# Forming the sums of fields and squares in 64 by 64 tiles, and making the last chunk ready in two halves

**Profile.** The page is one execution under the profiler, slowest core; times in us unless marked ns, Lnnn a source line. Parts: engine busy times, 40 slices in busy tenths (PEclk is TensorE's granted clock), DMA queues, the critical chain, the costliest instruction groups (busy, mean ns, idle before and its releaser), DMA issues.

```text
span 193.3 us, 7990 instructions
## 1 busy us (share of the span) xinstructions
PE 179.6 (93%) x3438; PEld 153.7 (80%) x3438; DVE 134.8 (70%) x445; ACT 117.1 (61%) x321; POOL 127.8 (66%) x150
## 2 busy tenths in 40 slices
PE   1799999964799999999999999999999999999895
PEld 1455555353688999999999899999999999998794
DVE  6620799999999999996839673929691929596200
ACT  2236787975380978794739562919580947585521
POOL 2877788788777777777777777777777777710000
PEclk9999999999669999999999999999999999999978
DMA  4999200000000000000000100100011100000000
GB/s 134 271 239 247 57 10 12 17 7 15 11 16 15 17 17 17 17 16 14 17 17 15 22 14 17 15 16 14 17 17 17 19 15 15 17 12 3 3 3 0
DMA packets 12487, 6.95 MB, mean 36 GB/s; under 512 B 3346, under 2 KB 12178, under 8 KB 12452
## 3 DMA queue, kind: packets, MB, share of 16 engines
q1 hardware_dynamic: 8356, 4.33, 9.8%
q0 software_dynamic: 4096, 2.11, 6.4%
HBM read 6.43 MB, written 0.00 MB: 33 GB/s over the span
## 4 chain that ended last, share of the span: by engine, by line
PE 69%; DVE 17%; DMA 4%; POOL 4%; ACT 3%; issue 3%; DVEq 0%
PE psum L639 67%; DVE moved_near L388 6%; DMA rows<-in_rows,idx 4%; POOL rows L304 4%; PE psum L685 2%; DVE moved_far L364 2%; DVE pairs L442 2%; DVE moved_far L376 1%; DVE pairs L447 1%; ACT w_sb L532 1%; DVE w_sb L462 1%; ACT blocks L518 1%; DVE stems L430 1%; ACT near_first L539 1%; DVE moved_square L411 1%
## 5 line engine op out<-in xcount | busy, mean ns | idle before, releaser
L304 POOL DMA_INDIRECT rows<-in_rows,idx x128 | 126.6, 989 | 41.4 <-issue 38.7
L639 PE MATMUL psum<-blocks,pairs 64*64 64x64 f32 (+1 forms) x1536 | 37.5, 226 | 3.1 <-DVE w_space L458 2.7
L639 PEld LDWEIGHTS psum<-blocks,pairs 64*64 64x64 f32 (+1 forms) x1536 | 34.0, 139 | 8.0 <-issue 7.0
L518 ACT COPY blocks<-stems 32x256 f32<-32x256 f32 x64 | 25.5, 399 | 0.6
L639 PE MATMUL psum<-w_rest,w_sb 128*128 128x400 f32 x64 | 23.6, 533 | 1.0 <-DVE w_rest L331 1.0
L442 DVE TENSOR_TENSOR pairs<-psum,stems 128x224 f32<-128x224 f32 (+6 forms) x112 | 23.9, 283 | 0.5
L532 ACT COPY left_space<-psum 32x128 f32<-32x128 f32 x64 | 16.5, 258 | 10.1 <-PE psum L639 9.4
L639 PEld LDWEIGHTS psum<-w_rest,w_sb 128*128 128x128 f32 x64 | 12.9, 204 | 11.5 <-issue 2.5
L532 ACT COPY w_sb<-psum 32x128 f32<-32x128 f32 x64 | 16.5, 258 | 7.8 <-PE psum L639 7.1
L447 DVE TENSOR_TENSOR pairs<-psum,stems 128x512 f32<-128x512 f32 x32 | 20.5, 681 | 0.0
L639 PE MATMUL psum<-left_space,top 128*128 128x128 f32 (+1 forms) x144 | 20.2, 296 | 0.2 <-ACT left_space L631 0.2
(11 more groups left out here) (81 smaller groups left out, 226.0 us busy)
## 6 DMA issues: line engine op xcount, KB each, us to landing
w_sb<-in_L_rec_W SPq DMA_DIRECT2D x4, 512.0 KB, 7.1
rows<-in_rows,idx POOLq DMA_INDIRECT x128, 2.4
top<-in_W_top SPq DMA_DIRECT2D x2, 512.0 KB
w_space<-in_L_rec_W SPq DMA_DIRECT2D x2, 256.0 KB, 3.4
w_sb<-in_L_rec_W SPq DMA_DIRECT2D x4, 128.0 KB, 6.4
ids_sb<-in_ids SPq DMA_DIRECT2D x1, 64.0 KB, 1.8
dense<-in_dense_ctx SPq DMA_DIRECT2D x1, 32.0 KB, 4.1
top_ctx<-in_W_top SPq DMA_DIRECT2D x1, 32.0 KB
```

The source lines that it names most:

```text
L304: pool.indirect_dma_start(rows[:, c % CT, j * D:(j + 1) * D], None, table, bass.IndirectOffsetOnAxis(idx[:, g:g + 1], 0)).then_inc(gathere ...
L518: last = nc.scalar.copy(blocks[own, slot, :, q, :], fields[own, :, :])
L639: return nc.tensor.matmul(*args, **kw)
```

**Starting point.**

| | before |
|---|---|
| median of three runs, us | 195.29 (193.78 to 195.32) |
| profiled execution, us | 195.11 |
| its span from first to last instruction, us | 193.3 |
| TensorE matmul busy | 179.6 us, 93% |
| TensorE weight load busy (overlaps) | 153.7 us, 80% |
| VectorE busy | 134.8 us, 70% |
| ScalarE busy | 117.1 us, 61% |
| GpSimd busy | 127.8 us, 66% |
| gathers, GpSimd | 128 of 989 ns |
| gathers issued in each 10 us from 70 to 170 us | 8 |
| mean granted TensorE clock | 0.973 |
| chain that ended last | TensorE 69%, VectorE 17%, DMA 4%, GpSimd 4%, ScalarE 3%, issue 3% |

**Task.**

```python
e = stack([tbl_f[ids[:, f]] for f in range(32)], axis=1)       # 512 x 32 x 32
x = e; res = []
for W in (W0, W1):                                             # 1024 x 128, 4096 x 128
    z = einsum('bhd,bmd->bhmd', e, x).reshape(b, 32 * x.shape[1], 32)
    x = einsum('bpd,pj->bjd', z, W)
    res.append(x)
out = sum(concatenate(res, axis=1), axis=-1)                   # 512 x 256
h = maximum(concatenate([out, dense_ctx], axis=1) @ W_top1 + b_top1, 0)
h = maximum(h @ W_top2 + b_top2, 0)
y = h @ W_top3                                                 # 512 x 1
```

**Change tried.** The sums of fields and squares, formed by 128 by 64 tiles with 128 columns between the far pairs and the near pairs, are formed by 64 by 64 tiles with 64 columns, ahead of the far pairs; two PSUM banks are shared by them and the far pairs, half a bank each. One semaphore now tells that both are formed. VectorE makes the far products before the near products, with a semaphore of their own. Squares are saved first, then fields, and the far sums after both; the sums with the weights follow that order. For the first two chunks ScalarE saves the fields. The last chunk is turned, multiplied, copied to blocks and formed in two parts of four groups, the second with its own gather semaphore. LATE falls from 7 to 6, tower step 0 goes ahead of the sums of its turn, and the last add_parts goes behind the dense part of the last tower step.

```diff
+        WIDE_COL = BANK // 2
-        far_bank = psum[:, 2, :].rearrange("p (x h) -> p h x", h=HALF)
-        wide_bank = psum[:, 3, :].rearrange("p (x r f) -> p r f x", r=F // F4, f=F4)
+        far_bank = psum[:, 2:4, 0:WIDE_COL].rearrange("p b (x h) -> p h b x", h=HALF)
+        wide_bank = psum[:, 2:4, WIDE_COL:BANK].rearrange("p r (n q k f) -> p k f n r q", q=TWO, k=F // F4, f=F4)
+        def side_of(sums, side):
+            return sums.rearrange("p f (n s r q) -> p s f n r q", s=QPC, r=2, q=TWO)[:, side]
...
-        LATE = 7
+        LATE = 6
+        FIELDS_BY_ACT = 2
+        def parts_of(c):
+            if c < NC - 1:
+                return [(c, 0, GC)]
+            return [(c, 0, QUAD), (c + 1, QUAD, GC)]
...
             def save_far(c):
...
                 dve.wait_ge(far_formed, c + 1)
-                nc.vector.tensor_copy(chunk_of(far_t, c), far_bank).then_inc(far_saved, 1)
-                dve.wait_ge(wide_formed, c + 1)
-                for side in range(QPC):
...
+                if c >= FIELDS_BY_ACT:
+                    for side in range(QPC):
+                        fields = side_of(chunk_of(field_t, c), side)
+                        for k in range(F // F4):
+                            last = nc.vector.tensor_copy(fields[k * F:(k + 1) * F],
+                                                         wide_bank[side * SIDE:side * SIDE + F, k])
+                    last.then_inc(fields_saved, 1)
+                dve.wait_ge(squares_saved, c + 1)
+                if c < FIELDS_BY_ACT:
+                    dve.wait_ge(fields_saved, c + 1)
+                nc.vector.tensor_copy(chunk_of(far_t, c).rearrange("p h (b x) -> p h b x", b=2), far_bank
+                                      ).then_inc(far_saved, 1)
...
             def form_chunk(c):
-                pe.wait_ge(blocks_ready, c + 1)
-                pe.wait_ge(products_ready, c + 1)
...
-                for n in range(QUAD):
-                    for side in range(QPC):
-                        g = side * QUAD + n
-                        last = mm(psum[side * SIDE:(side + 1) * SIDE, 3, n * P:(n + 1) * P], stems[:, slot, g, :],
-                                  blocks[:, slot, g, :, :].rearrange("p q h -> p (q h)"), start=True, stop=True)
-                last.then_inc(wide_formed, 1)
...
+                for part, first, end in parts_of(c):
+                    pe.wait_ge(blocks_ready, part + 1)
+                    if c and not first:
+                        pe.wait_ge(fields_saved, c)
+                        pe.wait_ge(squares_saved, c)
+                        pe.wait_ge(far_saved, c)
+                    for g in range(first, end):
+                        n, side = divmod(g, QPC)
                         for r, own in enumerate(halves):
+                            mm(psum[halves[side], 2 + r, WIDE_COL + n * SIDE:WIDE_COL + (n + 1) * SIDE],
+                               stems[own, slot, g, :],
+                               blocks[own, slot, g, r * TWO:(r + 1) * TWO, :].rearrange("p q h -> p (q h)"),
+                               start=True, stop=True, tile_position=(own.start, halves[side].start))
+                    pe.wait_ge(far_products_ready, part + 1)
...
+                    if end == GC:
+                        last.then_inc(far_formed, 1)
+                    pe.wait_ge(products_ready, part + 1)
+                    if c and not first:
+                        pe.wait_ge(near_saved, c * 2)
...
+                    if end == GC:
+                        last.then_inc(near_formed, 1)
...
-                    pe.wait_ge(far_saved, c + 1)
-                    sum_terms(1, far_t, v_far, 0)
-                    pe.wait_ge(fields_saved, c + 1)
-                    sum_terms(0, field_t, w0_sb, HALF)
-                    pe.wait_ge(squares_saved, c + 1)
-                    sum_terms(1, square_t, v_square, HALF + F4)
+                    pe.wait_ge(squares_saved, c + 1)
+                    sum_terms(1, square_t, v_square, 0)
+                    pe.wait_ge(fields_saved, c + 1)
+                    sum_terms(0, field_t, w0_sb, SQUARED)
+                    pe.wait_ge(far_saved, c + 1)
+                    sum_terms(1, far_t, v_far, SQUARED + F4)
```

More of the change, by code:

```diff
@@ L186, in build @@
         blocks_ready = sem("blocks_ready")
+        far_products_ready = sem("far_products_ready")
         products_ready = sem("products_ready")
+        gathered_last = sem("gathered_last")
         w0_turned = sem("w0_turned")
@@ L210, in build @@
         far_formed = sem("far_formed")
-        wide_formed = sem("wide_formed")
         near_formed = sem("near_formed")
@@ L305, in _ @@
                                             bass.IndirectOffsetOnAxis(idx[:, g:g + 1], 0)
-                                            ).then_inc(gathered[c % CT], 16)
+                                            ).then_inc(gathered_last if c == NC - 1 and j >= QUAD
+                                                       else gathered[c % CT], 16)
         @block.vector
@@ L421, in add_moved, with turn_rows @@
                 nc.vector.tensor_tensor(v, v, psum[:, v_bank(NEAR_AT + k), :], ALU.add).then_inc(v_added, 1)
-            def turn_rows(c):
-                dve.wait_ge(gathered[c % CT], (c // CT + 1) * GC * 16)
-                if c >= SLOTS:
+            def turn_rows(c, first, end):
+                if end < GC:
+                    dve.wait_ge(gathered[c % CT], (c // CT * GC + end) * 16)
+                elif first:
+                    dve.wait_ge(gathered_last, (end - first) * 16)
+                else:
+                    dve.wait_ge(gathered[c % CT], (c // CT + 1) * GC * 16)
+                if c >= SLOTS and not first:
                     dve.wait_ge(products_ready, c - SLOTS + 1)
@@ L429, in turn_rows, with form_products @@
                     dve.wait_ge(near_formed, c - SLOTS + 1)
[L430 to L444, removed]
+                own = rows[:, c % CT, first * D:end * D]
+                nc.vector.transpose(stems[:, c % SLOTS, first:end, 0:F], own).then_inc(stems_ready, 1)
+                nc.vector.transpose(turned[c % SLOTS][:, first * F:end * F], own).then_inc(rows_turned, 1)
+            def form_products(c, n, first, end):
+                dve.wait_ge(rows_turned, n + 1)
+                dve.wait_ge(stems_ready, n + 1)
+                own = pairs[:, c % SLOTS, first:end, :]
+                by_quarter = turned[c % SLOTS][:, first * F:end * F].rearrange("p (g u f) -> p g u f", u=4, f=F4)
+                fields = stems[:, c % SLOTS, first:end, 0:F].rearrange("p g (u f) -> p g u f", u=4)
+                shape = [P, end - first, F4, F4]
                 for half in range(2):
@@ L450, in form_products, with prepare @@
                         fields[:, :, 2 * half + 1, :].unsqueeze(2).to_broadcast(shape), ALU.mult)
+                last.then_inc(far_products_ready, 1)
+                for s in range(1, F4):
+                    m, start = F4 - s, near_row(s, 0, 0)
+                    last = nc.vector.tensor_tensor(own[:, :, start:start + 4 * m].rearrange("p g (u i) -> p g u i", u=4),
+                                                   by_quarter[:, :, :, 0:m], fields[:, :, :, s:F4], ALU.mult)
                 last.then_inc(products_ready, 1)
+            def prepare(c):
+                for n, first, end in parts_of(c):
+                    turn_rows(c, first, end)
+                    form_products(c, n, first, end)
             def save_far(c):
@@ L457, in save_far @@
                 dve.wait_ge(far_formed, c + 1)
-                nc.vector.tensor_copy(chunk_of(far_t, c), far_bank).then_inc(far_saved, 1)
-                dve.wait_ge(wide_formed, c + 1)
-                for side in range(QPC):
[L461 to L468, removed]
+                if c >= FIELDS_BY_ACT:
[10 more added lines that the diff above has]
+                                      ).then_inc(far_saved, 1)
+            prepare(0)
             dve.wait_ge(near_cleared, 1)
@@ L474, in _ @@
             form_moved_near_squares().then_inc(moved_near_ready, 1)
-            turn_rows(1)
-            form_products(1)
+            prepare(1)
             dve.wait_ge(left_saved, F // 2 * 3 // 4)
@@ L485, in _ @@
             save_far(0)
-            turn_rows(2)
-            form_products(2)
+            prepare(2)
             save_far(1)
@@ L493, in _ @@
                     save_far(c - 1)
-                turn_rows(c)
-                form_products(c)
+                prepare(c)
                 if c < LATE:
@@ L502, in form_blocks @@
             def form_blocks(c):
-                act.wait_ge(stems_ready, c + 1)
-                if c >= SLOTS:
-                    act.wait_ge(near_formed, c - SLOTS + 1)
                 slot = c % SLOTS
[L508 to L515, removed]
-                    yield
[L517 to L520, removed]
+                for n, first, end in parts_of(c):
+                    act.wait_ge(stems_ready, n + 1)
```

(79 more changed lines are left out.)

**Forecast.** TensorE and GpSimd's gathers were both to limit the kernel at its end; the tiles' gain would mostly become waiting, so only the tail's 2.4 us came off 195.3 us, giving 192.9 us, range 191.0 to 195.2.

**Outcome.** Slower: a run takes 2.7% more time than it did.

The change made the kernel slower: 199.75 us median of four runs (198.31 to 200.99), beside 194.53 us for the kernel before (193.75 to 195.32). The ratio is 1.0266, with a 95% interval of 1.0176 to 1.0356. The profiled execution took 200.99 us, the longest of the four, with a span of 199.2 us, 5.9 us more than before; the medians lie 5.2 us apart.

What follows compares the result with a forecast made beforehand.

Steps and rivals of the forecast that it cites:

- the tiles: Sums of fields and squares: 0.58 us instead of 1.08, about 6 us over 13 chunks, mostly becoming waiting for gathered rows.
- the tail: Kernel's end, after the last gathered rows: far pairs formed at about 174.3 instead of 176.7, saving about 2.4 us.
- The gathers as the second limit: From about 70 us: GpSimd gathers eight row groups every 10 us, unaffected by the change, meeting TensorE's limit at the end.
- The halves: Last chunk: only four groups left after rows at about 171.8, so far pairs form at about 174.3 instead of 176.7.
- the saves behind the far pairs stay as long: Last chunk: the saves after the far pairs keep their length, so about 2.4 us of the 195.3 go.
- the rival: Before the last chunk: TensorE idles, clock falls, tail matmuls partly slower, about 197.5 us; chance 0.12 for slower by over 1%.

**Why the prediction was wrong.**

The main cause of the slower time is one wait in the first part of the kernel. ScalarE now saves the second chunk's fields, as the last work of its list for that chunk, and VectorE, which may save the far sums only after that, stands still for 6.15 us with the eight additions to v_near (the folded near weights) behind it in its program. The forming of the third chunk starts at 64.09 instead of 60.96 us. With that save alone given back to VectorE the third chunk was formed at 59.01 us and the kernel took 1.0032 of the time before instead of 1.0266. With the additions only moved ahead of the wait, ScalarE's work unchanged, it took 1.0087. What the wait costs differs between executions, but the profiles with and without it stay apart. LATE below is the chunk from which the other engines save the chunk before ahead of making the next one ready. With the wait in place the fourth chunk was formed at 71.52 us (the changed kernel), 71.01 us (LATE at 7 again) and 69.67 us (the last chunk whole again). Without it that was at 66.82 us (the fields given back), 66.64 us (the fields given back, LATE at 7 and the last chunk whole) and 67.75 us (the additions ahead). In the kernel before it was 67.55 us.

The prediction was 192.9 us (191.0 to 195.2) with 0.60 for faster; the kernel took 199.75 us. Point by point:

- **What it left out (the step that failed).** It summed the tiles and the tail, and took the first part of the kernel as unchanged. But the diff moves two chunks' fields to ScalarE and makes VectorE wait for them, and in the profile before the chain that ended last ran through VectorE and ScalarE right there, from 44.0 to 57.1 us. The two profiles give 3.13 us for it at the third chunk: 1.75 us from the later first addition (58.90 against 57.15), and 1.38 us from the additions behind it, which wait for turns that are slower at a lower clock. Another 0.84 us came up to the fourth chunk.
- **The gathers as the second limit: wrong.** The prediction took the gathers as a pace of their own that meets TensorE's at the end, and read the gap between the last gather (169.00) and the turning of its rows (171.93) as the gather's landing. But in the kernel before, VectorE was busy with eight field copies up to 171.90 (a row of its timeline of 160 to 193.3 us):

```profile
169.53 2.37 DVE L462 COPY left_space<-psum 32x128 f32<-32x128 f32 x8
```

By the page's median of 2.4 us from issue to landing, an estimate puts the rows there at about 171.4. After the change the last gather is issued at 167.86 and its chunk turned at 176.81. Even with the fields given back, LATE at 7 and the last chunk whole, the rows of the gather issued at 168.46 were turned at 171.22, right behind VectorE's last save. With no limit from the gathers, the halves could gain little more than the 0.40 us for which TensorE stood idle ahead of the last chunk in the kernel before.
- **The halves: -2.4 us forecast, about +0.8 us measured.** Forming the last chunk in two halves was to bring its far pairs forward. But TensorE came to the last chunk at 179.85, so halves that are ready early save nothing. They push back the moment from which the saves may run, because one semaphore tells only at the end of both parts that squares, fields and far pairs are formed. From the forming of the last chunk to its first sums it took 3.61 us before, 4.93 us in halves, and 4.16 us with the chunk whole again. In that last case TensorE still waits 0.48 us for the squares, with which the sums now begin. That the saves behind the far pairs stay as long held for their length, not for their start.
- **The tiles: less than half the size.** The smaller tiles for fields and squares were to save 0.5 us a chunk. From the start of one forming to the matmuls behind it, the mean of the eleven chunks from the fifth on, the last left out, was 3.02 us before and 2.82 us after, so 0.20 us. The 1.08 us of the old tiles is the length of a block of records that overlaps with its neighbours; from start to start it was 0.98 us, and the new ones take 0.62 us; the far and near pairs with them took 0.1 to 0.2 us more. With the fields given back, LATE at 7 and the last chunk whole, the eleven turns of the main loop from the fifth chunk to the last took 99.97 us against 101.39 us before, 0.13 us a turn. Forming gained 2.4 us of this, and 0.8 us went again at two places where a tower's last layer stands ahead of the sums: the sums now begin with the squares, and TensorE waits for ScalarE to save them (0.18 and 0.21 us in the rows, more from start to start).
- **LATE at 6: not costed.** TensorE waits 0.85 us for the blocks of the seventh chunk. With LATE at 7 again that wait was gone and the turn shorter by 0.95 us.
- **The clock: the rival named the right engine and the wrong place.** It had TensorE idle before the last chunk and the tail run partly at a lower clock, for about 197.5 us, a figure given without a sum. The tail was no worse than before: the last tower's first layer took 5.47 us before and 5.46 us after. In the first part the granted clock mattered. TensorE was busy for 5.02 of the 10 us from 40 to 50 in the kernel before, and the clock was 0.68 from 50 to 60 us and 1.00 from 60 to 70 us. After the change TensorE was busy for 6.13 and 5.97 us in the two stretches from 40 to 60, and the clock was 0.92 and 0.84 in them and 0.72 from 60 to 70 us, while TensorE worked through the third chunk and the first sums. That is a mean between the two levels, 1.2 and 2.4 GHz; the block of 32 tile matmuls took 1.13 us there and 0.69 us at the full clock. With the second fields given back to VectorE the clock was 0.91 from 50 to 60 us and 1.00 from 60 to 70 us. But the low clock does not go with this wait alone: it was 0.84 from 60 to 70 us with the additions moved ahead of the wait, and 0.88 with the wait in place and the last chunk whole. So the low clock cost time here in the kernel before as well as after the change, when it cost 0.44 us in that one block; what it adds to the difference between the two was not tested by itself.

On why the save of the far sums waits for that of the fields: the two now lie in halves of the same two PSUM banks, where they had banks of their own. The Trainium skill, page "PSUM — Partial Sum Buffer", section "PSUM bank collisions raise a hardware error", states that two engines may not access one bank in the same quadrant of partitions at once, reads against reads included. No run here shows such a collision; what the trace shows is its price as an order, 6.15 us of VectorE.

What stays open: the profile after and some of the experiments' have a gap of 0.4 to 1.1 us within the near pairs of the fourth chunk, for which the profile shows no releaser. It is missing in two of the experiments (with the last chunk alone whole, and with the additions ahead), and its cause stays open.

**What to carry to other kernels.**

When a change moves work to an engine that seems free, ask where in that engine's program the work lands, who waits for it, and what stands behind that wait; here 2.1 us of copies cost 3.5 to 4.5 us, by the two runs that undid the wait, because another engine's urgent work stood behind them. When results that several engines save are packed into shared banks, as here, their saves become a sequence, and the semaphore that tells that all is formed sets the start of every save. Before a transfer is called the limit, check whether the engine that takes it up was busy until that same moment.

**What the runs showed of the hardware.**

The same layer at the tail took one of two times. The 32 matmuls of the last tower's first layer took 5.46 or 5.47 us in four of the eight profiles, the kernel before and the changed one among them, and 3.84 us in the other four, among them that with only the second fields given back. The granted clock from 180 to 190 us was 0.83 in the kernel before, and 1.00 with these fields given back. The row of that layer with the fields given back, from the timeline of 164 to 193 us:

```profile
186.02 3.84 PE L685 MATMUL psum<-left_space,top 128*128 128x128 f32 x32 [0.46 <-ACT left_space L591]
```

The layer is programmed alike in all of them, and the kernel before alone had spans from 191.2 to 194.9 us at mean granted clocks from 0.973 to 0.991. So it is unlikely that an edit made the layer's 1.6 us. They are as much as the waits for LATE and for the halves together, and those were therefore read from starts within the traces and not from the times.
